# Third layer's token tiles and weights quantised in parts, shared units scaled in the split, probability rows one unit earlier

## The chip, the core and the metric

One core of a Trainium2 chip. The metric is device time in microseconds of one launch, from inputs in HBM to output in HBM. Engines: TensorE (PE; its weight loads are PEld in the profile), VectorE (DVE), ScalarE (ACT), GpSimd (POOL) and SyncE's DMA queue (SP). Each engine runs its own instructions in the order in which they are written, and waits for others through semaphores.

## What is computed

Four gated layers, each an attention onto a context of 1500 rows and then a mixture of experts, on 8 batches of 56 tokens with 256 features:

```
x = x + tanh(g_xattn[l]) * xattn_l(layernorm(x), ctx)        l = 0..3
x = x + tanh(g_ffn[l])   * ffn_l(layernorm(x))
```

The change touches the third layer's attention (l = 2) and the mixtures of l = 0 and l = 1. In the third layer the query and output projections are quantised, weights and tokens alike:

```
def _dyn_quant(x):
    s = jnp.maximum(jnp.max(jnp.abs(x), axis=-1, keepdims=True) / 127.0, EPS)
    q = jnp.clip(jnp.round(x / s), -127.0, 127.0)
...
    y = jnp.einsum('bnc,oc->bno', qx, qw) * (sx * sw[:, 0])
    return y + b
```

The second layer's mixture has shared units beside the routed ones:

```
    g = g * cw[:, :, None]
    shared = jax.nn.silu(xt @ ws1) * (xt @ ws3) @ ws2
    out = shared / (k + 1) + moe_out * (k / (k + 1))            k = 4
```

## The kernel before

Every product in f32 is made of three passes of TensorE on split operands: a rounded lead, and the rest that the lead leaves. ACT copies leads, DVE and POOL subtract for the rests. TensorE's program is one hand-written order, and so is each other engine's.

**Attention (l = 0, 2, 3).** Each of 8 batches B runs `batch(B)`, once in TensorE's program, once in ACT's and once in DVE's. Inside it TensorE interleaves the score rounds of batch B (`score_round`, L730), the turns of the eight rings of weights (`turn(B, p)`, L751), the products with the values (`values`, L769), the keys and values of batch B + 1 (L639), and at the end the head sums (`heads_to_rows`, L780 and L783). DVE takes scores out of PSUM with mask and maximum (`take_scores`, L1916), copies the middle third of every turn (`turned`, L1929), subtracts for the keys' rests (`key_rest`, L1857 for l = 0, L1860 for l = 2), takes values (L1878), and divides by the sums (`normalise`, L1941 and L1947), which writes half a token tile of `onat`. TensorE's turn p + 1 can't write the middle bank until DVE has made its copy of turn p.

After each second batch (B = 1, 3, 5) a tile of 128 tokens is whole, and DVE's `prepare_tile` follows `normalise` at once. For l = 2 it adds a row (L1824), quantises the tile in seven instructions (`fake_quantise`, L1787 to L1793) and adds the gated output row to x (L1797), nine instructions on 128x256 or less, each waiting for the one before. Tile 3 is prepared in `attention_end`. TensorE turns tiles 0 to 2 in batch 7.

In batch 7 of l = 0 DVE also runs `gather_rows` (L1809 to L1817, indices for layer 1) and `fake_quantise(w2T)` on all four weight tiles (128x1024), between the copies of turns 4 and 5.

**Mixtures.** Units of up to 128 hidden rows (27, 20, 8 and 9 of them for l = 0 to 3). TensorE at step c runs `up(c)` (12 matmuls), the unit's probability row spread over 128 partitions (`probabilities`, L1006), and `down(c - 2)` (6 matmuls). ACT makes silu, the leads of later weights and of the activation; DVE in `activate(c)` multiplies by the up half (L2180), weighs the product (L2184 for a shared unit, L2189 for a routed one, in units from `WEIGHED_FROM` on) and subtracts the lead (L2192). `SHARED` is the number of shared units, 3, 4, 0 and 1, which come first. At c = `SHARED[l]` TensorE turns the routing weights (`probabilities_to_rows`, L989) and waits until DVE has split them (`probability_rows`, L2165 and L2166). For l = 0 TensorE turns the third layer's weights in step 0 and DVE copies them out after `activate(1)` (L2210); POOL splits weights (L323) and from step 1 gathers context rows (L347).

Of the kernel before, what the change touches and what calls it, by code (L numbers as in the profile page):

```python
# [13 lines left out]
NB, NQ, QP = 8, 56, 64  # L14
TT, D, KT = 4, 256, 2
# [16 lines left out]
SHARED = [3, 4, 0, 1]  # L32
WEIGHED_FROM = [3, 0, 0, 1]
WEIGHED_BASE = [0, 24, 44, 52]
PB_BASE = [0, 24, 40, 48]
# [36 lines left out]
def flamingo_kernel(nc, A, out):  # L72
# [4 lines left out]
    with ctx:  # L77
# [13 lines left out]
        onat = sb("onat", [128, TT, D])  # L91
# [526 lines left out]
        def _(pe):  # L618
# [336 lines left out]
            def mixture(l):  # L955
# [29 lines left out]
                def probabilities_to_rows():  # L985

                    pe.wait_ge(sem("cw_ready"), l + 1)
                    for t in range(TT):
                        last = nc.tensor.transpose(P[6][0:E, 128 * t:128 * t + 128], lg[:, 9, t, 0:E], ident[:, :])  # L989
                    last.then_inc(sem("pr_psum"), 1)  # L990
                    pe.wait_ge(sem("pr_sb"), l + 1)

                def probabilities(c):

                    m, i = divmod(c, 3)
                    j = c - first
                    if l == 0 and i == 1:
                        pick = pair_pick[:, 128 * (m - 1):128 * (m - 1) + 128]
                    else:
                        e = 2 * m - 2 + i // 2 if l == 0 else j  # L1000
                        pick = picks[:, e:e + 1].broadcast_to([128, 128])
# [27 lines left out]
                for c in range(N + LAG):  # L1029
# [4 lines left out]
                    for r in (0, 1) if c == 1 else (c,) if 2 <= c < N else ():  # L1034
                        if r == first:
                            if l == 0:
# [235 lines left out]
        def _(act):  # L1272
# [213 lines left out]
            def mixture(l):  # L1486
# [41 lines left out]
                def lead(c):  # L1528
# [6 lines left out]
                    else:  # L1535
                        act.wait_ge(sem("gu_taken"), n0 + c + 1)
                    nc.scalar.activation(act_b[:, k, 0, 0:NB * NQ], sg[:, k, :], ACT.Copy).then_inc(sem("act_hi"), 1)

# [180 lines left out]
        def _(dve):  # L1719
# [86 lines left out]
            def gather_rows():  # L1806
# [10 lines left out]
                V.tensor_copy(grow[0:GR, :], gidx[0:GR, 0, :]).then_inc(sem("rows_ready"), 1)  # L1817

            def prepare_tile(l, t):

# [27 lines left out]
            def attention(l, part, groups=()):  # L1848
# [102 lines left out]
                def batch(B):  # L1951
# [5 lines left out]
                    take_scores(B, 1, 0, (1, 2, 3))  # L1957
                    turned(B, 1)
                    if more:
                        key_rest(B + 1, 0, KBANK[0])  # L1960
# [11 lines left out]
                    if B == 0 and l == 0:  # L1972
                        mean(1, 1)
                    if ends:
                        output_cols(l, 0, 3)
                    turned(B, 4)
                    if l == 0 and not more:
                        gather_rows()
                        fake_quantise(w2T).then_inc(sem("w2n_ready"), 1)
                    if more:  # L1980
# [37 lines left out]
                    normalise(B)  # L2018
                    if B % 2 and more and l:
                        prepare_tile(l, B // 2)  # L2020
# [137 lines left out]
            def mixture(l):  # L2158
# [10 lines left out]
                def activate(c):  # L2169
# [21 lines left out]
                    dve.wait_ge(sem("act_hi"), n0 + c + 1)  # L2191
                    V.tensor_tensor(act_b[:, k, 1, 0:NB * NQ], sg[:, k, :], act_b[:, k, 0, 0:NB * NQ].bitcast(F32), ALU.subtract  # L2192
                                    ).then_inc(sem("act_ready"), 1)

# [3 lines left out]
                for c in range(N):  # L2198
# [306 lines left out]
```

## Time and profile before

| | |
|---|---|
| median of 3 runs | 1675.85 us (1674.29 to 1681.8) |
| the profiled execution | 1678.25 us |
| its span, first to last instruction | 1676.1 us |
| PE busy | 1555.6 us (93%) |
| DVE busy | 1109.7 us (66%) |
| ACT busy | 955.4 us (57%) |
| POOL busy | 494.0 us (29%) |
| mean granted TensorE clock | 0.966 |

The span is one profiled execution; 2.15 us lie around it. It is read by stage: l = 0 attention ends near 392 us, its mixture near 506, the windowed attention of l = 1 near 652, its mixture near 753, attention of l = 2 near 1145, and l = 3 runs to the end.

### The profile page before, as it was taken

How to read it: one execution, taken by the hardware profiler on the slowest of the kernel's cores; microseconds unless marked ns; L12 is line 12 of the kernel's file. 1: busy time of each engine (PE TensorE's matmuls, PEld its weight loads, DVE VectorE, ACT ScalarE, POOL GpSimd, SP SyncE). 2: the span in 40 equal slices, each digit the busy share in tenths (PEclk: the TensorE clock that was granted, in tenths of full speed). 3: DMA queues.
4: the chain of work that ended last, by engine and by line, in shares of the span. 5: the costliest groups of instructions: out<-in, count | busy, mean ns of one | idle time of the engine just before them, and what ended most of it. 6: DMA issues, size and time to landing. Idle time of an engine off the chain costs nothing.

```text
span 1676.1 us, 36435 instructions
## 1 busy us (share of the span) xinstructions
PE 1555.6 (93%) x14186; PEld 1290.3 (77%) x14186; DVE 1109.7 (66%) x2625; ACT 955.4 (57%) x1597; POOL 494.0 (29%) x494
## 2 busy tenths in 40 slices
PE   5999999998998898898999999998999999999986
PEld 3788888876995567786878878776778888888865
DVE  6677777776556554556776777667566666666655
ACT  3666666654554444544665666554475566765653
POOL 1222222205547611552221212204553223442012
PEclk9999999998999998998999999997999999999988
DMA  4111111005630212321211111012120111100020
GB/s 160 43 43 43 43 43 43 2 2 148 189 82 19 56 38 109 87 73 43 65 53 42 54 55 54 2 49 90 38 75 1 39 38 39 38 2 1 2 71 26
DMA packets 40480, 87.99 MB, mean 52 GB/s; under 512 B 7720, under 2 KB 28248, under 8 KB 37112
## 3 DMA queue, kind: packets, MB, share of 16 engines
q1 hardware_dynamic: 38120, 78.96, 14.9%
q0 software_dynamic: 2192, 6.72, 1.4%
q8 instruction: 114, 1.87, 0.5%
q14 instruction: 54, 0.44, 0.1%
HBM read 85.20 MB, written 0.46 MB: 51 GB/s over the span
## 4 chain that ended last, share of the span: by engine, by line
PE 82%; DVE 9%; ACT 3%; POOL 2%; issue 2%; DMA 1%; SPq 0%; DVEq 0%; ACTq 0%; POOLq 0%
PE P L639 40%; PE P L751 16%; PE P L769 8%; PE P L730 7%; PE P L780 2%; PE P L1163 1%; PE P L1154 1%; POOL area L390 1%; PE P L1251 1%; PE P L1135 1%; PE P L1006 1%; POOL win L347 1%; PE P L963 1%; PE P L1104 1%; DVE h L1764 1%
## 5 line engine op out<-in xcount | busy, mean ns | idle before, releaser
L275 POOL TENSOR_TENSOR C<-area,C 128x750 fp32r<-128x750 f32 x92 | 167.3, 1838 | 360.6 <-ACT C L1287 360.6
L1343 ACT ACTIVATE area<-P 125x448 f32<-125x448 f32 x384 | 203.9, 542 | 102.4 <-PE P L751 101.0
L639 PE MATMUL P<-C,ws 128*128 128x500 f32 x864 | 219.2, 403 | 0.5 <-ACT SUP L1328 0.5
L639 PEld LDWEIGHTS P<-C,ws 128*128 128x128 f32 x864 | 160.7, 193 | 36.9 <-issue 7.5
L1929 DVE COPY area<-P 125x448 f32<-125x448 f32 x192 | 119.5, 623 | 92.0 <-PE P L751 91.6
L730 PE MATMUL P<-K,Qm 32*112 32x500 f32 x1728 | 141.6, 418 | 4.7 <-DVE K L1857 1.6
L639 PE MATMUL P<-ws,C 128*125 128x256 f32 x1152 | 145.6, 284 | 0.0
L639 PEld LDWEIGHTS P<-ws,C 128*125 128x125 f32 x1152 | 138.2, 186 | 7.5 <-issue 6.7
L769 PE MATMUL P<-area,v 125*32 125x112 f32 x4608 | 142.7, 264 | 0.8 <-ACT hT L1362 0.7
L769 PEld LDWEIGHTS P<-area,v 125*32 125x32 f32 x4608 | 106.8, 110 | 42.1 <-issue 17.7
L639 PE MATMUL P<-hs,wus_a 128*128 128x448 f32 x444 | 119.8, 390 | 3.7 <-POOL wus_b L323 2.7
L301 POOL TENSOR_TENSOR SUP<-tmp,SUP 128x500 fp32r<-128x500 f32 x48 | 59.7, 1263 | 179.7 <-DVE tmp L1869 179.7
L751 PE MATMUL P<-ident,Sk 112*125 112x112 f32 x768 | 102.5, 285 | 10.3 <-DVE area L1929 6.8
L751 PEld LDWEIGHTS P<-ident,Sk 112*125 112x125 f32 x768 | 93.2, 193 | 22.6 <-issue 10.4
L751 PE MATMUL P<-ident,area 112*125 112x112 f32 x768 | 100.7, 283 | 7.7 <-DVE area L1929 4.1
L1878 DVE COPY v<-P 125x512 f32<-125x512 f32 x126 | 81.9, 686 | 37.5 <-PE P L769 24.8
L751 PEld LDWEIGHTS P<-ident,area 112*125 112x125 f32 x768 | 92.0, 192 | 18.8 <-issue 11.6
L1334 ACT ACTIVATE area<-area,nm 112x1500 f32<-112x1500 f32 x64 | 98.6, 1541 | 9.4 <-DVE nm L1898 9.4
L1334 ACT ACTIVATE Sk<-Sk,nm 112x1500 f32<-112x1500 f32 x64 | 98.6, 1541 | 9.0 <-DVE nm L1898 9.0
L1322 ACT ACTIVATE K<-P,cols 128x500 fp32r<-128x500 f32 x96 | 64.6, 675 | 66.2 <-PE P L639 66.1
L730 PEld LDWEIGHTS P<-K,Qm 32*112 32x112 f32 x1728 | 68.7, 172 | 41.3 <-issue 21.7
L639 PEld LDWEIGHTS P<-hs,wus_a 128*128 128x128 f32 x444 | 89.9, 205 | 12.9 <-POOL wus_b L323 3.0
(311 smaller groups left out, 3109.6 us busy)
## 6 DMA issues: line engine op xcount, KB each, us to landing
area<-in_ctxT SPq DMA_DIRECT2D x24, 1500.0 KB, 6.6
wu<-in_up SPq DMA_DIRECT2D x37, 256.0 KB, 3.1
wu<-in_up SPq DMA_DIRECT2D x36, 192.0 KB, 2.9
maskf<-in_mask SPq DMA_DIRECT2D x16, 328.1 KB
wd<-in_down SPq DMA_DIRECT2D x37, 128.0 KB, 2.1
win<-in_wo SPq DMA_DIRECT2D x4, 512.0 KB, 4.6
wd<-in_down SPq DMA_DIRECT2D x18, 96.0 KB, 2.3
maskraw<-in_mask SPq DMA_DIRECT2D x8, 187.5 KB
```

The source lines that it names most:

```text
L275: nc.gpsimd.tensor_tensor(C[:, 1, o, c0:c0 + NCTX // 2], ctxT[:, o, c0:c0 + NCTX // 2], C[:, 0, o, c0:c0 + NCTX // 2].bitcast(F32), ALU.su ...
L301: nc.gpsimd.tensor_tensor(SUP[:, 1, o, CH * c:CH * c + CH], sup_f[:, g % 2, :], SUP[:, 0, o, CH * c:CH * c + CH].bitcast(F32), ALU.subtrac ...
L639: ins = nc.tensor.matmul(out, w(wi, k), x(xi, k), start=first and j == 0, stop=last and j == 2)
L730: last = nc.tensor.matmul(P[j][0:PR, 0:CH], Qm[r, qi, o, :], K[r, ki, o, CH * c:CH * c + CH], start=i == 0, stop=i == 2)
L751: last = nc.tensor.transpose(P[TURN[g]][0:CT, PR * j:PR * j + PR], S[n % RINGS][0:PR, c0:c0 + CT], ident[0:PR, 0:PR])
L769: last = nc.tensor.matmul(P[5][r:r + 32, c0:c0 + PR], v[0:CT, j, 32 * p:32 * p + 32], PT[0:CT, p % 2, j // 4, PR * (j % 4):PR * (j % 4) + PR],
L780: last = nc.tensor.matmul(P[5][:, 128 * k:128 * k + 128], oTs[:, k, s, :], ident2[:, 32 * s:32 * s + 128], start=s == 0, stop=s == 3)
L1322: nc.scalar.activation(dst, src, ACT.Identity, bias=cols[:, col:col + 1]).then_inc(sem("k_hi"), 1)
L1334: nc.scalar.activation(S[n % RINGS][0:PR, :], S[n % RINGS][0:PR, :], ACT.Exp, bias=nm[0:PR, p:p + 1], accum_out=rsum[0:PR, B % 2, p:p + 1] ...
L1343: nc.scalar.activation(PT[0:CT, p % 2, g, 0:4 * PR], P[TURN[g]][0:CT, 0:4 * PR], ACT.Copy).then_inc(sem("pt_act"), 1)
L1878: V.tensor_copy(v[0:CT, 2 * j:2 * j + 2, :].rearrange("p j d -> p (j d)"), P[bank][0:CT, :]).then_inc(sem("v_ready"), 1)
L1929: V.tensor_copy(PT[0:CT, p % 2, 1, 0:4 * PR], P[TURN[1]][0:CT, 0:4 * PR]).then_inc(sem("pt_dve"), 1)
```

## The change

1. The third layer's weights and the gather indices: DVE does them in parts at batches 1 to 5 of l = 0, one part per batch, ahead of the copy of turn 4 (`weights_prepared`). Batch 7 has none of it.
2. The token tiles of l = 2: `tile_lead` (row added, maximum, scale, reciprocal) stands after the copy of turn 1 in batches 2, 4 and 6, and `tile_rest` (the other four steps and the sum into x) ahead of the copy of turn 4. The call after `normalise` is left for l = 3 only.
3. Shared units of l = 1: L2184 and its semaphore go. ACT's copy of the lead has the scale 1/5, and the subtraction becomes a scalar_tensor_tensor with the same scale.
4. The routing weights are turned at step `ROWS_AT` = 2, 3, 0, 1 instead of 3, 4, 0, 1, and TensorE's wait for DVE's split moves ahead of the first `probabilities`.

```diff
-WEIGHED_FROM = [3, 0, 0, 1]
-WEIGHED_BASE = [0, 24, 44, 52]
+WEIGHED_FROM = [3, 4, 0, 1]
+WEIGHED_BASE = [0, 24, 40, 48]
+ROWS_AT = [2, 3, 0, 1]
...
                     last.then_inc(sem("pr_psum"), 1)
-                    pe.wait_ge(sem("pr_sb"), l + 1)
...
                     j = c - first
+                    if j == 0:
+                        pe.wait_ge(sem("pr_sb"), l + 1)
...
-                        if r == first:
+                        if r == ROWS_AT[l]:
...
-                    nc.scalar.activation(act_b[:, k, 0, 0:NB * NQ], sg[:, k, :], ACT.Copy).then_inc(sem("act_hi"), 1)
+                    shared = float(1.0 / (MOE[l]["K"] + 1.0)) if l == 1 and c < first else 1.0
+                    nc.scalar.activation(act_b[:, k, 0, 0:NB * NQ], sg[:, k, :], ACT.Copy, scale=shared).then_inc(sem("act_hi"), 1)
...
+            def weights_prepared(B):
+
+                if B == 1:
+                    gather_rows()
+                if B == 2:
+                    quantise_lead(w2T[:, :, :], 0, TT)
+                if B == 3:
+                    quantise_scaled(w2T[:, :, :], 0, TT)
+                if B == 4:
+                    quantise_rounded(w2T[:, :, :])
+                if B == 5:
+                    V.tensor_tensor(w2T[:, :, :], w2T[:, :, :], by_row(5, 0, TT), ALU.mult).then_inc(sem("w2n_ready"), 1)
...
                     turned(B, 1)
+                    if l == 2 and B in (2, 4, 6):
+                        tile_lead(B // 2 - 1)
...
+                    if l == 0:
+                        weights_prepared(B)
+                    if l == 2 and B in (2, 4, 6):
+                        tile_rest(B // 2 - 1)
                     if ends:
                         output_cols(l, 0, 3)
                     turned(B, 4)
-                    if l == 0 and not more:
-                        gather_rows()
-                        fake_quantise(w2T).then_inc(sem("w2n_ready"), 1)
...
-                    if B % 2 and more and l:
+                    if B % 2 and more and l == 3:
                         prepare_tile(l, B // 2)
...
-                        if c < first:
-                            last = V.tensor_scalar(sg[:, k, :], sg[:, k, :], 1.0 / (K + 1.0), None, ALU.mult)
-                        elif l == 3:
+                        if l == 3:
...
-                    if c == first:
+                    if c == ROWS_AT[l]:
                         probability_rows()
```

DVE at the border of batches 1 and 2 of l = 2, before (L1947 is `normalise`, L1824 to L1797 the tile, L1916 the score takes, L1929 the copy of turn 0):

```order
L1947 TENSOR_TENSOR onat<-P,factors 64x8x16 x2
L1824 TENSOR_TENSOR onat<-onat,rows 128x256
L1787 TENSOR_REDUCE sm<-onat 128x1
L1788 TENSOR_SCALAR sm<-sm 128x1
L1789 RECIPROCAL sm<-sm 128x1
L1790 TENSOR_TENSOR onat<-onat,sm 128x256
L1791 TENSOR_SCALAR onat<-onat 128x256
L1792 TENSOR_SCALAR onat<-onat 128x256
L1793 TENSOR_TENSOR onat<-onat,sm 128x256
L1797 SCALAR_TENSOR_TENSOR x<-rows,tg,x 128x256
L1916 ISA area,mx<-P,maskf 112x500
L1916 ISA mx 112x1
```

In the changed program (lines 50 or so further on) the tile's first four instructions stand in batch 2 behind the copy of turn 1 (L1979) and ahead of the next batch's first key rest (L1910):

```order
L1966 ISA Sk,mx<-P,maskf 112x500
L1966 ISA mx 112x1
L1979 COPY area<-P 125x448
L1858 TENSOR_TENSOR onat<-onat,rows 128x256
L1824 TENSOR_REDUCE sm<-onat 128x1
L1825 TENSOR_SCALAR sm<-sm 128x1
L1826 RECIPROCAL sm<-sm 128x1
L1910 SCALAR_TENSOR_TENSOR K<-P,cols,K 128x500
```

So the copy of turn 0 has one take ahead of it instead of nine tile instructions and one take.

TensorE in the mixture of l = 1, steps 2 to 4, before (wds are down weights, wus up weights, L989 the turn of the routing weights, L1006 the first probability row):

```order
L639 MATMUL P<-act_b,wds 128x448 x6
L639 MATMUL P<-hs,wus_b 128x448 x12
L639 MATMUL P<-act_b,wds 128x448 x6
L639 MATMUL P<-hs,wus_a 128x448 x12
L989 MATMUL P<-ident,lg 16x128 x4
L1006 MATMUL P<-pT,picks 128x448
L639 MATMUL P<-act_b,wds 128x448 x6
```

and in the changed program:

```order
L640 MATMUL P<-act_b,wds 128x448 x6
L640 MATMUL P<-hs,wus_b 128x448 x12
L990 MATMUL P<-ident,lg 16x128 x4
L640 MATMUL P<-act_b,wds 128x448 x6
L640 MATMUL P<-hs,wus_a 128x448 x12
L1008 MATMUL P<-pT,picks 128x448
```

Eighteen matmuls now stand between the turn and the row that needs DVE's split of it; before there was none.

## Rows read from the trace of the kernel before

**Rows 1.** Waits, TensorE, 760 to 1145 us: us in total, times, longest

```profile
PE P L751 <- DVE area L1929: 12.3, 3, 4.1
```

**Rows 2.** Timeline, border of batches 1 and 2, l = 2: start, us, engine, line

```profile
873.43 3.53 POOL L275 TENSOR_TENSOR C<-area,C 128x750 fp32r<-128x750 f32 x2 [0.69 <-ACT C L1287]
875.20 2.04 DVE L1824 TENSOR_TENSOR onat<-onat,rows 128x256 f32<-128x256 f32 x1
...
878.12 0.42 DVE L1790 TENSOR_TENSOR onat<-onat,sm 128x256 f32<-128x256 f32 x1
...
879.57 0.48 DVE L1797 SCALAR_TENSOR_TENSOR x<-rows,tg,x 128x256 f32<-128x256 f32 x1
...
881.36 1.75 PE L751 MATMUL P<-ident,Sk 112*125 112x112 f32 x8 [4.09 <-DVE area L1929]
```

**Rows 3.** Timeline, TensorE's last product of batches 1 to 6, l = 2

```profile
874.05 0.29 PE L783 MATMUL P<-rinv,spread 112*128 112x8 f32 x2
...
921.55 0.29 PE L783 MATMUL P<-rinv,spread 112*128 112x8 f32 x2
...
963.17 0.29 PE L783 MATMUL P<-rinv,spread 112*128 112x8 f32 x2
...
1010.61 0.29 PE L783 MATMUL P<-rinv,spread 112*128 112x8 f32 x2
...
1052.23 0.29 PE L783 MATMUL P<-rinv,spread 112*128 112x8 f32 x2
...
1101.04 0.29 PE L783 MATMUL P<-rinv,spread 112*128 112x8 f32 x2
```

**Rows 4.** Stretches, TensorE: us, busy (instructions), granted clock, DMA share, GB/s

```profile
373.00:378.00 5.00, 5.00 (x60) 0.66 0.02 5
882.00:886.00 4.00, 4.00 (x24) 0.61 0.07 30
```

**Rows 5.** Timeline, POOL and DVE, batch 3 of l = 2, which has no tile ahead

```profile
920.93 3.53 POOL L275 TENSOR_TENSOR C<-area,C 128x750 fp32r<-128x750 f32 x2 [0.69 <-ACT C L1287]
...
927.84 0.74 DVE L1860 SCALAR_TENSOR_TENSOR K<-P,cols,K 128x500 fp32r<-128x500 f32 x1 [0.90 <-ACT K L1322]
...
939.21 0.62 DVE L1929 COPY area<-P 125x448 f32<-125x448 f32 x1 [1.99 <-PE P L751]
```

**Rows 6.** Timeline, DVE, tile 3 in attention_end of l = 2

```profile
1134.19 0.68 DVE L1824 TENSOR_TENSOR onat<-onat,rows 128x256 f32<-128x256 f32 x1
```

**Rows 7.** Timeline, attention of l = 0: batch 2, then batch 7

```profile
200.02 0.62 DVE L1929 COPY area<-P 125x448 f32<-125x448 f32 x1 [2.40 <-PE P L751]
...
364.68 0.38 DVE L1809 CAST segf<-segf 128x448 f32<-128x448 int32 x1
...
366.63 1.21 DVE L1787 TENSOR_REDUCE sm<-w2T 128x4 f32<-128x1024 f32 x1
...
372.82 1.79 PE L751 MATMUL P<-ident,Sk 112*125 112x112 f32 x8 [1.98 <-DVE area L1929]
```

**Rows 8.** Timeline, mixture of l = 0, steps 1 to 5

```profile
403.06 1.27 DVE L2210 COPY w2T<-P 128x512 f32<-128x512 f32 x2
...
408.09 0.47 PE L1006 MATMUL P<-pT,picks 128*128 128x448 f32 x1 [1.35 <-DVE pT L2166]
...
416.29 0.67 PE L639 MATMUL P<-hs,wus_a 128*128 128x448 f32 x2 [2.66 <-POOL wus_b L323]
```

**Rows 9.** Line L2184: ns min/median/max, first and last start

```profile
L2184 DVE TENSOR_SCALAR sg<-sg x4: 393/990/1385, 668.1 to 682.4; 128x448 f32<-128x448 f32 x4
```

**Rows 10.** Timeline, mixture of l = 1, steps 3 to 7

```profile
674.97 2.68 PE L639 MATMUL P<-hs,wus_b 128*128 128x448 f32 x12 [1.50 <-DVE sg L2180]
...
685.96 0.74 PE L1006 MATMUL P<-pT,picks 128*128 128x448 f32 x1 [4.22 <-DVE pT L2166]
...
693.45 2.61 PE L639 MATMUL P<-hs,wus_b 128*128 128x448 f32 x12
...
697.32 2.62 PE L639 MATMUL P<-hs,wus_b 128*128 128x448 f32 x12
```

More of the change, by code:

```diff
@@ L1817, in gather_rows, with quantise_lead, by_row, quantise_scaled @@
                 V.tensor_copy(grow[0:GR, :], gidx[0:GR, 0, :]).then_inc(sem("rows_ready"), 1)
+            def quantise_lead(y, t0, t1):
+                step(V.tensor_reduce(sm[:, 4, t0:t1], y, AX.X, ALU.max, apply_absolute_value=True))
+                step(V.tensor_scalar(sm[:, 5, t0:t1], sm[:, 4, t0:t1], 1.0 / 127.0, 1e-8, ALU.mult, ALU.max))
+                step(V.reciprocal(sm[:, 6, t0:t1], sm[:, 5, t0:t1]))
+            def by_row(j, t0, t1):
+                return sm[:, j, t0:t1].rearrange("p (t o) -> p t o", o=1).broadcast_to([128, t1 - t0, D])
+            def quantise_scaled(y, t0, t1):
+                step(V.tensor_tensor(y, y, by_row(6, t0, t1), ALU.mult))
+            def quantise_rounded(y):
+                magic = 12582912.0
+                step(V.tensor_scalar(y, y, magic, magic, ALU.add, ALU.subtract))
+                step(V.tensor_scalar(y, y, 127.0, -127.0, ALU.min, ALU.max))
+            def weights_prepared(B):
[9 more added lines that the diff above has]
+                    V.tensor_tensor(w2T[:, :, :], w2T[:, :, :], by_row(5, 0, TT), ALU.mult).then_inc(sem("w2n_ready"), 1)
+            def tile_lead(t):
+                dve.wait_ge(sem("o_taken"), 8 * ATT[2] + 2 * t + 2)
+                step(V.tensor_tensor(onat[:, t, :], onat[:, t, :], rows[:, 0, :], ALU.add))
+                quantise_lead(onat[:, t:t + 1, :], t, t + 1)
+            def tile_rest(t):
+                y = onat[:, t:t + 1, :]
+                quantise_scaled(y, t, t + 1)
+                quantise_rounded(y)
+                V.tensor_tensor(y, y, by_row(5, t, t + 1), ALU.mult).then_inc(sem("o_ready"), 1)
+                step(add_gated(2, t, rows[:, 1, :]))
             def prepare_tile(l, t):
@@ L2191, in activate @@
                     dve.wait_ge(sem("act_hi"), n0 + c + 1)
-                    V.tensor_tensor(act_b[:, k, 1, 0:NB * NQ], sg[:, k, :], act_b[:, k, 0, 0:NB * NQ].bitcast(F32), ALU.subtract
-                                    ).then_inc(sem("act_ready"), 1)
+                    if l == 1 and c < first:
+                        V.scalar_tensor_tensor(act_b[:, k, 1, 0:NB * NQ], sg[:, k, :], float(1.0 / (K + 1.0)), act_b[:, k, 0, 0:NB * NQ].bitcast(F32),
+                                               ALU.mult, ALU.subtract).then_inc(sem("act_ready"), 1)
+                    else:
+                        V.tensor_tensor(act_b[:, k, 1, 0:NB * NQ], sg[:, k, :], act_b[:, k, 0, 0:NB * NQ].bitcast(F32), ALU.subtract
+                                        ).then_inc(sem("act_ready"), 1)
                 if l not in ATT:
```

## The prediction

> **What bounds the kernel now.** The page's first part shows TensorE busy for 93% of the span and its chain of work runs mostly through it, so a microsecond is won only where TensorE stands still, or runs at its lower clock after standing still. I therefore read TensorE's own waits next, stage by stage. In the attention of l = 2 the largest is three times for the copy of a turn by DVE, 12.3 us together, 4.1 us the longest [rows 1]. The timeline at one of them [rows 2] shows why: DVE works on a token tile from 875.20 to 880.05, and only then takes scores and makes the copy for which TensorE idles 4.09 us. The same pattern, a DVE block ahead of a copy, stands in batch 7 of l = 0, where TensorE idles 1.98 us [rows 7]. In the mixtures the waits are for the split routing weights (4.22 us in l = 1, 1.35 in l = 0), for DVE's product (1.50 in l = 1) and for POOL's weight split (2.66 in l = 0) [rows 8, 10]. All these are places that the change touches.
>
> **Part 1, token tiles of l = 2: removal.** The idle time alone undercounts. The time from one batch's last product to the next is 41.62 us twice (921.55 to 963.17, 1010.61 to 1052.23), and 47.50, 47.44 and 48.81 us in the three intervals that hold a tile [rows 3]. The excess over 41.62 is 5.88 + 5.82 + 7.19 = 18.9 us, against 12.3 us of idling. The rest is TensorE's clock: right after the wait at 881.36 the granted clock is 0.61 of full over 4 us of unbroken work [rows 4], so most of that stretch ran at 1.2 instead of 2.4 GHz. The even borders, where DVE has no tile, are what the odd ones become, so all 18.9 us should go. Nothing is late behind it there: the two undisturbed intervals agree to 0.01 us, as TensorE's own work would.
>
> **Part 1, what comes in.** The lead has an add, and 0.88 us for maximum, scale and reciprocal (877.24 to 878.12) [rows 2]. The add took 2.04 us at 875.20 but 0.68 in tile 3 [rows 6]; in the first case POOL's two subtractions ran from 873.43 to 876.96 [rows 2], and the add ended just after them. The new place comes later in the batch: in batch 3 POOL's subtractions end at 924.46, and the gap at the new place is the 0.90 us that ends at 927.84 [rows 5]. So I take 0.68: a lead of 1.56 us. DVE idles 0.90 us there, for ACT's key lead [rows 5]. So the key rest comes 0.66 us late. Behind it are queued three score takes and the copy of turn 2, for which TensorE's turn 3 waits. That costs between 0 and 0.66 us a batch; I take 0.3, three times 0.9 us. The rest of the tile takes 1.93 us (878.12 to 880.05) [rows 2] where DVE idles 1.99 us ahead of the copy of turn 4 [rows 5]: nothing. Net of part 1: 18.9 - 0.9 = 18.0 us; bounds 16.9 (0.66 us three times) and 18.9.
>
> The Trainium skill ("SBUF — State Buffer", Who interferes with whom) says that a DVE instruction with two SBUF inputs contends with a POOL instruction that reads SBUF, and that the later of the two is blocked until the other ends. The trace agrees with it in the 2.04 us beside 0.68. By that rule the lead would cost another 1.36 us wherever a POOL subtraction is still under way, and part 1 would give about 14 us instead of 18.
>
> **Part 2, weights of l = 0.** In batch 7 the block on DVE begins at 364.68 and TensorE gets its copy at 372.82, after 1.98 us of waiting [rows 7]. Taking it out gives at least these 1.98 us. More follows, since TensorE runs the next 5 us at a granted clock of 0.66 [rows 4], about 68% of it at the lower clock, which loses up to 1.7 us: at most 3.7. ScalarE's last exponentials become the next late thing, as turn 7 needs them; I take 3.0 us. The norm, the first leads and the loads of the mixture hang on this chain and move with it. What comes in is one part in each of batches 1 to 5. The largest, the indices, takes 1.95 us (364.68 to 366.63) [rows 7], the weights' parts 1.2 to 1.7 us (the reduction alone is 1.21 [rows 7]). They stand where DVE idles 2.40 us ahead of the copy of turn 4 [rows 7]. If that cover were gone in one batch, a late copy would hold TensorE's sixth key group by the same amount. I count nothing.
>
> **Part 3, mixture of l = 1.** TensorE starts the unit after the last disturbed one at 693.45, and from then on a unit takes 3.87 us [rows 10]. L2184 goes four times, at 393 to 1385 ns, median 990 [rows 9]. The first brings unit 0, the routing weights behind it and the product of unit 1 forward by about 0.9 us, so the step at 674.97 begins at 674.1 and 0.6 of its 1.50 us wait stays. Its wait of 4.22 us for the routing weights goes if DVE's split is in time. TensorE then does step 3 (3.87 us without its 0.2 us probability row, and with a turn of four short products, some 0.5 us: 4.2 us) and steps 4 and 5 at 3.87 us: 674.1 + 4.2 + 2 x 3.87 = 686.0, where it was 693.45. That is 7.4 us. The split ended at 685.9 before [rows 10]. It moves one DVE unit ahead, 3.9 us at TensorE's pace, and two more L2184 ahead of it go, 1.8 us at 0.9: 680.2. TensorE needs it at 674.1 + 4.2 + 2.45 for the up half = 680.8. The margin of 0.6 us is thin; I take 7.0 us, bounds 5.0 (the split 2.4 us later) and 7.4. ScalarE's scale and DVE's three-operand subtraction take the place of instructions of the same shape; a take of K with three operands in rows 5 is 0.74 us for 500 columns, so little is added.
>
> **Part 4, mixture of l = 0.** Rows one step ahead remove the 1.35 us wait at 408.09, but the turn now needs the banks that DVE's copy of the third layer's weights frees at 403.06 + 1.27 = 404.33 [rows 8]. Without the wait TensorE was at the turn's end at 406.74. Ahead of that lie the turn (0.5 us), twelve up matmuls and six down ones (a unit's 3.87 us [rows 10] are 19 matmuls of 0.204, so 2.45 and 1.22), and it would come to the turn at 402.5. A new wait of some 1.9 us takes the old one's place, with down(0) behind it. Both lie ahead of the wait that ends last: POOL's split, for which TensorE stood 2.66 us until 416.29 [rows 8], and which POOL reaches after eight gathers that nothing in the change moves. So the waits up to 416.29 were 4.0 us in sum and stay so. I count 0; bounds -1 and +1.7 us, as the clock can fall at another place. For l = 2 and l = 3 the order is as before.
>
> **Sum.** 18.0 + 3.0 + 7.0 + 0 = 28.0 us. The profiled execution took 1678.25 us with a span of 1676.1; it would become 1650.25. It stands 2.4 us above the median of the runs, 1675.85, so the median becomes 1647.9 us, 1.7% faster. The bounds of the parts, all to one side, give gains of 22.9 (16.9 + 2.0 + 5.0 - 1) to 31.7 us (18.9 + 3.7 + 7.4 + 1.7): 1644.2 to 1653.0.
>
> **Rivals.** (a) *The split is late in l = 1.* L2184 is slow because POOL's splits run beside it [rows 9]; the subtraction that takes over the scale can be held in the same way, and the routing weights' chain of small steps too. Then TensorE keeps about 4 us of the waits and the time is 1652. For: the thin margin. Against: one DVE instruction fewer per unit.
>
> (b) *The lower clock stays.* If the stretches at 1.2 GHz have to do with more than the waits ahead of them, the idling goes and they stay: 18.9 - 12.3 = 6.6 us in l = 2 and about 2 in l = 0 and l = 1, so 1656.5. Against: the undisturbed intervals agree to 0.01 us [rows 3]. The Trainium skill ("TensorE: Matmul & The Clock Gate", What's actually happening) says that the point at which the clock changes varies, since the gate looks at activity by a window that runs freely. By the trace the same wait of 4.1 us cost 5.8 to 7.2 us, so a new short wait can cost its double or nothing.
>
> (c) *The wait comes back inside the even batches.* If POOL holds the lead's add, the lead is 2.92 us in a gap of 0.90, TensorE waits 2.0 us at turn 3 and pays the clock once more, 1.8 us: 3 x 3.8 = 11.4 instead of 0.9, so 1658.4. Against: POOL's context work ends before.
>
> (d) *Slower than before.* The change puts eleven blocks into gaps: five in l = 0 and six in l = 2. The forecast gain is spent when they cost 28.0 / 11 = 2.5 us each, which needs every block to be late by about 1.5 us and the clock to fall after it. With 3.5 us each they cost 38.5 us and the time is about 1686. The mechanism is DVE held by POOL in every gap; against it speak the gaps of 1.99 and 2.40 us [rows 5, 7], which are as long as the blocks.
>
> (e) *Nothing moves*, because the odd borders wait for something else behind the tile: within 8 us of before. Against: the even borders show no such wait.
>
> **How the numbers follow.** Forecast 0.73, (a) 0.13, (b) 0.06, (c) 0.04, (d) 0.02, (e) 0.02. The time is that of the forecast, 1647.9. The range from 1642 to 1657 holds the forecast's bounds with 2 us of spread from run to run, (a), and (b): 0.9 of the cases less their own error. A measurement of this kernel tells about 0.5%, 8.4 us, from no change. Faster by more than that: forecast, (a), (b) and (c), 0.96. Same: (e), 0.02. Slower: (d), 0.02.
>
> **What would show it.** In l = 2 the intervals between the last products of batches should be 41.6 to 42.1 us throughout, with no TensorE wait above 0.7 us for the copy L1979 there. In l = 0 the 1.98 us wait should be gone and the mixture begin 3 us earlier relative to the start. In l = 0's mixture a new wait of about 1.9 us should stand ahead of L990, and the wait for POOL's split should still end it. In l = 1 there should be no wait of TensorE at the first probability row, and unit 6, which began at 693.45, should stand 7 us nearer to unit 0. I am wrong if even batches of l = 2 show a new wait with the clock down behind it, if the split of l = 1 is still waited for, or if the clock is down where TensorE has not idled.

## The result and the profile after

| | before | changed |
|---|---|---|
| median | 1676.94 us (4 runs, 1674.29 to 1681.8) | 1648.18 us (4 runs, 1643.98 to 1650.32) |
| ratio, 95% interval | | 0.9825 [0.9806, 0.9845] |
| profiled execution, its span | 1678.25, 1676.1 us | 1649.48, 1647.3 us |
| PE busy | 1555.6 us (93%) | 1547.8 us (94%) |
| DVE busy | 1109.7 us | 1100.3 us |
| mean granted clock | 0.966 | 0.970 |

The change makes the kernel 1.75% faster, and the time lies 0.3 us from the predicted 1647.9. A fourth run of the kernel before moved its median from 1675.85 to 1676.94 us, so the gain is 28.8 us where 28.0 were predicted. A total can be right by errors that cancel, so it is read by stage. Each stage is read from one profiled execution of each kernel. The page first: the chain that ended last is still TensorE's.

```profile
PE 86%; DVE 7%; ACT 4%; issue 2%; POOL 1%; DMA 0%; SPq 0%; DVEq 0%; ACTq 0%; POOLq 0%
```

TensorE's waits in the attention of l = 2, same stretch as [rows 1] (us in total, times, longest). The copy of a turn, 12.3 us before, is gone from the top, and no other wait has grown into its place:

```profile
PE P L651 <- DVE onat L1796: 3.4, 1, 3.4
PE P L627 <- DVE h L1767: 1.8, 2, 0.9
PE P L752 <- ACT area L1345: 1.5, 2, 1.0
```

The last product of batches 0 to 6 there, timeline of TensorE, answering [rows 3]:

```profile
821.92 0.29 PE L784 MATMUL P<-rinv,spread 112*128 112x8 f32 x2
863.57 0.29 PE L784 MATMUL P<-rinv,spread 112*128 112x8 f32 x2
905.36 0.29 PE L784 MATMUL P<-rinv,spread 112*128 112x8 f32 x2
946.98 0.29 PE L784 MATMUL P<-rinv,spread 112*128 112x8 f32 x2
988.76 0.29 PE L784 MATMUL P<-rinv,spread 112*128 112x8 f32 x2
1030.38 0.29 PE L784 MATMUL P<-rinv,spread 112*128 112x8 f32 x2
1072.38 0.29 PE L784 MATMUL P<-rinv,spread 112*128 112x8 f32 x2
```

The intervals are 41.65, 41.79, 41.62, 41.78, 41.62 and 42.00 us, 250.46 in sum. Before, the same six were 268.96 us. So this stage gave 18.5 us, with 18.0 predicted. Of these, 0.3 us lie in the first interval (41.97 before), which holds no tile and which the change doesn't touch; the three that held a tile gave 18.2. DVE's timeline in batch 2 shows the lead of the tile at its new place:

```profile
868.34 0.62 DVE L1979 COPY area<-P 125x448 f32<-125x448 f32 x1
868.87 0.41 DVE L1858 TENSOR_TENSOR onat<-onat,rows 128x256 f32<-128x256 f32 x1
869.32 0.42 DVE L1824 TENSOR_REDUCE sm<-onat 128x1 f32<-128x256 f32 x1
869.77 0.15 DVE L1825 TENSOR_SCALAR sm<-sm 128x1 f32<-128x1 f32 x1
869.96 0.16 DVE L1826 RECIPROCAL sm<-sm 128x1 f32<-128x1 f32 x1
870.16 0.74 DVE L1910 SCALAR_TENSOR_TENSOR K<-P,cols,K 128x500 fp32r<-128x500 f32 x1
```

The add takes 0.41 us where it took 2.04 in [rows 2], and the whole lead 1.3 us (868.87 to 870.16) in a gap of about 0.9. It sticks out by 0.4 us, and the three even batches exceed 41.62 by 0.17, 0.16 and 0.38 us.

TensorE's waits in the mixture of l = 0, timeline, answering [rows 8]:

```profile
398.46 0.60 PE L990 MATMUL P<-ident,lg 128*16 128x128 f32 x4 [1.03 <-DVE w2T L2265]
...
411.14 0.68 PE L640 MATMUL P<-hs,wus_a 128*128 128x448 f32 x2 [2.69 <-POOL wus_b L324]
```

As forecast, the wait for the routing weights' split is replaced by one for DVE's copy of the third layer's weights, and POOL's split still ends last. The copy's wait was 1.03 us instead of the 1.9 I had worked out.

In the mixture of l = 1 the wait of 4.22 us is gone. DVE ends its split (L2219) at 676.75, and TensorE comes to the row at 677.90 without waiting:

```profile
676.14 0.61 DVE L2219 TENSOR_TENSOR pT<-P,pT 16x448 fp32r<-16x448 f32 x1
```
```profile
677.90 0.37 PE L1008 MATMUL P<-pT,picks 128*128 128x448 f32 x1
...
683.18 2.60 PE L640 MATMUL P<-hs,wus_b 128*128 128x448 f32 x12
```

Unit 6 begins 23.50 us behind unit 0 (659.68 to 683.18), where it was 30.39 (663.06 to 693.45, [rows 10]): 6.9 us. Unit 3 still waits a little for DVE's product, 0.25 us where it was 1.50:

```profile
671.27 1.06 PE L640 MATMUL P<-hs,wus_b 128*128 128x448 f32 x4 [0.25 <-DVE sg L2233]
```

The account, each stage as the distance between the same two instructions of TensorE in both traces:

| stretch | before | after | gain | predicted |
|---|---|---|---|---|
| start to the end of batch 0, l = 0 (not changed) | 99.15 | 96.03 | 3.1 | 0 |
| l = 0, batches 1 to 6 (five parts added) | 249.70 | 249.78 | -0.1 | 0 |
| l = 0, batch 7 | 32.88 | 29.37 | 3.5 | 3.0 |
| end of it to the last down products, l = 0 | 123.25 | 123.11 | 0.1 | 0 |
| from there to the routing scores of l = 1 (not changed) | 154.65 | 157.95 | -3.3 | 0 |
| mixture of l = 1, routing scores to output turn | 92.19 | 85.30 | 6.9 | 7.0 |
| l = 2, batches 1 to 6 | 268.96 | 250.46 | 18.5 | 18.0 |

The remaining stretches, all of unchanged code, agree within 0.3 us. Two stages that nobody touched moved by 3.1 and -3.3 us and cancelled by luck. That is the clock: in the first stage its granted mean was 0.97 before and 1.00 in the changed kernel, in the second 0.98 and 0.95, and TensorE's waits of more than 0.5 us in the second agree to 0.1 us. The last section shows two of the places. For the same reason a whole time can't tell an effect of 1 to 3 us in this kernel. The experiments below are read by stage, and their medians stand beside it.

How far one stage can be trusted differs too. The mixture of l = 1 took 84.65 to 85.30 us in the nine kernels that have the change in it. The mixture of l = 0, from the start of unit 0 to the turn of the output, took 112.89 to 115.77 us in the seven that have the changed code there, by where the clock fell.

### The profile page after: what moved, and what is told of

It reads as the page before. It is cut to its first block, busy times and chain, and to the rows that moved or that the text cites. A ratio compares the mean times of both kernels' runs of the same rounds, so it can differ in the third digit from the quotient of the medians.

```text
span 1647.3 us, 36434 instructions
## 1 busy us (share of the span) xinstructions
PE 1547.8 (94%) x14186; PEld 1283.8 (78%) x14186; DVE 1100.3 (67%) x2621; ACT 955.0 (58%) x1597; POOL 495.0 (30%) x494
## 4 chain that ended last, share of the span: by engine, by line
PE 86%; DVE 7%; ACT 4%; issue 2%; POOL 1%; DMA 0%; SPq 0%; DVEq 0%; ACTq 0%; POOLq 0%
PE P L640 42%; PE P L752 17%; PE P L770 8%; PE P L731 7%; PE P L781 2%; PE P L1106 1%; PE P L1165 1%; PE P L1137 1%; PE P L1156 1%; PE P L1253 1%; PE P L1008 1%; PE P L964 1%; PE P L662 1%; PE P L1099 1%; DVE h L1767 1%
## 5 line engine op out<-in xcount | busy, mean ns | idle before, releaser
L640 PE MATMUL P<-C,ws 128*128 128x500 f32 x864 | 214.2, 396 | 0.5 <-ACT SUP L1330 0.5
L640 PEld LDWEIGHTS P<-C,ws 128*128 128x128 f32 x864 | 157.2, 188 | 36.1 <-issue 7.5
L1979 DVE COPY area<-P 125x448 f32<-125x448 f32 x192 | 119.6, 623 | 84.7 <-PE P L752 84.2
L752 PEld LDWEIGHTS P<-ident,area 112*125 112x125 f32 x768 | 90.0, 188 | 15.1 <-issue 11.6
L1966 DVE CUSTOM_DVE_ANT_0 area<-P,maskf 112x500 f32<-112x500 f32 x132 | 86.1, 674 | 17.2 <-PE P L731 14.4
```

What stands on the lines that cost most here:

```text
L640: ins = nc.tensor.matmul(out, w(wi, k), x(xi, k), start=first and j == 0, stop=last and j == 2)
L752: last = nc.tensor.transpose(P[TURN[g]][0:CT, PR * j:PR * j + PR], S[n % RINGS][0:PR, c0:c0 + CT], ident[0:PR, 0:PR])
L1966: V.tensor_tensor_reduce(dst, src, maskf[0:PR, B % 2, CH * c:CH * c + CH], 1.0, -3.0e38, ALU.add, ALU.max, mx[0:PR, p, c:c + 1]).then_inc( ...
L1979: V.tensor_copy(PT[0:CT, p % 2, 1, 0:4 * PR], P[TURN[1]][0:CT, 0:4 * PR]).then_inc(sem("pt_dve"), 1)
```

## The experiments

All are made from the changed kernel. The kernel before ran beside them at 1675.81 to 1678.55 us median.

**Token tiles undone.** The two calls in the even batches go, and `prepare_tile` follows `normalise` again.

```diff
-                    if l == 2 and B in (2, 4, 6):
-                        tile_lead(B // 2 - 1)
...
-                    if l == 2 and B in (2, 4, 6):
-                        tile_rest(B // 2 - 1)
...
-                    if B % 2 and more and l == 3:
+                    if B % 2 and more and l:
                         prepare_tile(l, B // 2)
```

> The changed kernel with the token tiles of l = 2 prepared whole after batches 1, 3 and 5 again, all else as changed. Theory (each part is worth the excess of its own stage): the three intervals between last products grow from 41.8 to 42.0 back to 47.4 to 48.8 us, and the time is 1648.2 + 18.5 = 1666.7 us. Rival (the stretches of lower clock are not caused by the three waits): only the 12.3 us of idling come back, 1660.5 us, and the intervals are 45.7 us.

1666.1 us (1661.06 to 1669.62), ratio 0.9929 [0.9899, 0.9958]. The intervals of l = 2 become 41.64, 48.76, 41.64, 48.05, 41.62 and 47.51 us, 269.2 in sum, 18.8 more than in the changed kernel. The three waits are back, and with them the clock. TensorE's waits and, below, a stretch behind the first wait (us, busy, granted clock):

```profile
PE P L752 <- DVE area L1979: 12.3, 3, 4.1
```
```profile
870.00:874.00 4.00, 4.00 (x22) 0.50 0.00 0
```

So 6.5 of the 18.8 us are not idle time but what full work at 1.2 GHz cost. It differs from wait to wait: over the 8 us behind the three waits of 4.1 us the granted clock is 0.61, 0.71 and 0.79 here, and the intervals exceed 41.62 by 7.1, 6.4 and 5.9 us; in the kernel before it is 0.79, 0.79 and 0.60, and they exceed it by 5.9, 5.8 and 7.2. Each excess is the wait and the share of the 8 us that the clock took, within 0.2 us. Part 1 carries 18.2 us by the trace of before and 18.8 by this one, and the rival that the lower clock stays has fallen.

**Lead of the tiles at the old border.** Only `tile_lead` moves back, directly behind `normalise` of batches 1, 3 and 5.

```diff
-                    if l == 2 and B in (2, 4, 6):
-                        tile_lead(B // 2 - 1)
...
+                    if B % 2 and more and l == 2:
+                        tile_lead(B // 2)
```

> Against the changed kernel: the lead of each token tile of the third layer (add, maximum, scale, reciprocal) stands directly behind the division by the sums in batches 1, 3 and 5, where it was before the change; the rest of the tile stays in the even batches, ahead of the copy of turn 4. It tells how a wait is priced and whether the place in the batch matters or only the length of the block. Theory (POOL's subtractions hold the add there, 2.04 us instead of 0.68, and the clock falls after the wait): the block is 2.92 us instead of the 4.85 us of the kernel before, so TensorE waits 4.09 - 1.93 = 2.16 us for the copy of turn 0, and with the clock at the price of before (18.9 us of interval for 12.3 us of idling, 1.54) each of the three intervals is 41.62 + 3.3 = 44.9 us; about +10 us in all against the changed kernel, 1658. Rival A (a wait of 2.2 us is too short for the clock to fall): intervals of 43.8 us, +6 us, 1654. Rival B (the length of the block alone decides, the add is not held: 1.56 us): wait of 0.8 us, intervals of 42.4 us, +2 us, 1650.

1653.41 us (1648.1 to 1656.2), ratio 0.9843 [0.9808, 0.9878]. Timeline of POOL, DVE and TensorE at the first border:

```profile
861.04 3.53 POOL L276 TENSOR_TENSOR C<-area,C 128x750 fp32r<-128x750 f32 x2 [0.68 <-ACT C L1289]
...
862.81 2.04 DVE L1858 TENSOR_TENSOR onat<-onat,rows 128x256 f32<-128x256 f32 x1
...
867.00 1.12 PE L752 MATMUL P<-ident,Sk 112*125 112x112 f32 x8 [2.13 <-DVE area L1979]
```
```profile
867.00:871.00 4.00, 4.00 (x55) 1.00 0.70 297
```

The add is 2.04 us again, beside POOL's two subtractions and ending just after them, and 0.41 us six microseconds later, with POOL idle. So the place costs 1.6 us. The Trainium skill ("SBUF — State Buffer", Who interferes with whom) describes such blocking between DVE with two SBUF inputs and POOL; the trace agrees by these two numbers. The wait is the predicted 2.1 us, three times. But the clock stayed at 1.00 behind all three, and the intervals are 43.94, 43.94 and 43.96 us, which is rival A's 43.8. Rival A's reason, that a wait of 2.2 us is too short for the clock to fall, doesn't hold as a rule: in the next run it falls behind 1.99 us. My theory priced a wait at 1.54 times its length whatever its length; here 2.13 us cost 2.3, while in the run above 4.09 cost 5.9 to 7.1.

**Weights of l = 0 undone.** Indices and weights return to batch 7.

```diff
-                    if l == 0:
-                        weights_prepared(B)
...
                     turned(B, 4)
+                    if l == 0 and not more:
+                        gather_rows()
+                        fake_quantise(w2T).then_inc(sem("w2n_ready"), 1)
```

> The changed kernel with the gather indices and the quantising of the third layer's weights in batch 7 of l = 0 again. Theory: TensorE's wait of 2.0 us for the copy of turn 5 returns, the interval from batch 6 to batch 7 is 32.9 instead of 29.4 us, and the time is 1648.2 + 3.5 = 1651.7 us. Rival (the parts in batches 1 to 5 cost as much as they save): 1648.2 us, with the intervals of batches 1 to 5 below 41.6 us.

1651.77 us (1647.02 to 1662.1), ratio 0.9828 [0.9794, 0.9862]. The interval of batch 7 is 32.89 us against 29.37, the wait is back, and the clock behind it is 0.66 as in [rows 4]:

```profile
373.64 1.59 PE L752 MATMUL P<-ident,Sk 112*125 112x112 f32 x8 [1.99 <-DVE area L1979]
```
```profile
374.00:379.00 5.00, 5.00 (x68) 0.66 0.01 2
```

That is 3.5 us. 2.0 are the wait, the clock behind it costs up to 1.7 (0.34 of 5 us), and two smaller waits, told of below, take 0.2 back. The batches 1 to 5 take the same 41.6 us with and without their part, so the parts are free.

**Mixture of l = 1, its two halves undone.** Each alone, then both. Rows at step 4 again is one number; the shared scale is L2184 put back and the scale of ACT and DVE taken out.

```diff
-ROWS_AT = [2, 3, 0, 1]
+ROWS_AT = [2, 4, 0, 1]
```
```diff
-                    shared = float(1.0 / (MOE[l]["K"] + 1.0)) if l == 1 and c < first else 1.0
...
+                        if c < first:
+                            last = V.tensor_scalar(sg[:, k, :], sg[:, k, :], 1.0 / (K + 1.0), None, ALU.mult)
```

The rows alone:

> The changed kernel with the routing weights of l = 1 turned at step 4 again, the shared units still scaled in the split. Theory (the two halves of the change in l = 1 each shorten the same wait): DVE must make its two instructions after TensorE's turn, so at least the 1.35 us wait of l = 0 comes back at the first probability row, 1.5 to 3 us in all: 1649.7 to 1651.2. Rival (the scaling alone had removed the wait): 1648.2. Rival (the earlier turn alone did): the whole 6.9 us come back, 1655.1.

The shared scale alone:

> The changed kernel with L2184 back, the shared units of l = 1 scaled by an instruction of their own on DVE, the routing weights still turned at step 3. Theory: 0.9 us come back at unit 3, and the split is 2 to 3 us later, of which 0.6 us were free: TensorE waits 1.5 to 2.5 us for it, and the time is 1648.2 + 3 = 1651 us. Rival (only the earlier turn mattered): 1648.2 us and no wait at the first probability row.

Both:

> Against the changed kernel: both parts on the second layer's mixture are undone, the shared units' scaling in an instruction of its own and the routing weights turned at step 4. From the first product of the routing scores to the turn of the output that stage took 92.19 us before the change, 85.30 us in the changed kernel, 86.88 us with the rows alone undone and 87.16 us with the scaling alone undone. Theory (the two share their gain: either of them alone brings DVE's split of the routing weights most of the way, so each undone alone costs 1.6 to 1.9 us and both together 6.9): 91.5 to 92.5 us, with a wait of 4 us at the first probability row; the whole 1655. Rival (the effects are independent, and the rest of the 6.9 us came from the clock): 85.3 + 1.6 + 1.9 = 88.8 us, with a wait of 2.7 us or less.

| undone | median | wait at the row | routing scores to output turn |
|---|---|---|---|
| nothing | 1648.18 | none | 85.30 |
| rows | 1649.49 (1649.26 to 1653.87) | 1.35 | 86.88 |
| shared scale | 1645.88 (1645.38 to 1648.91) | 1.31 | 87.16 |
| both | 1654.16 (1650.27 to 1661.2) | 4.21 | 92.26 |

The ratios to the kernel before are 0.9832 [0.9802, 0.9861], 0.9801 [0.9775, 0.9827] and 0.9862 [0.9832, 0.9891]. The wait with both undone, from TensorE's timeline:

```profile
689.45 0.74 PE L1008 MATMUL P<-pT,picks 128*128 128x448 f32 x1 [4.21 <-DVE pT L2218]
```

The two halves are not additive. Each undone alone costs 1.6 and 1.9 us, together 7.0. Both stand clear of the 84.65 to 85.30 us that the stage takes in the nine kernels with both halves in it. Either half brings the split most of the way, and what is left is a wait of 1.3 us. From the shared scale alone I had expected a wait of 1.5 to 2.5 us and a cost of about 3, and got 1.31 and 1.9. The run with the scale undone is even the faster by its median, which is the clock of other stages and shows how little a whole time tells here.

**Rows of l = 0 undone.** `ROWS_AT[0]` is 3 again.

```diff
-ROWS_AT = [2, 3, 0, 1]
+ROWS_AT = [3, 3, 0, 1]
```

> Against the changed kernel: in the mixture of the first layer the routing weights are turned at step 3 again instead of step 2. Theory (POOL's weight split ends last in these steps, as I predicted): the wait of 1.0 us ahead of the turn for DVE's copy of the third layer's weights goes, a wait of 1.2 to 1.5 us at the first probability row comes in its place, the wait for POOL's split stays between 2.4 and 2.8 us and ends at the same distance from the start of the mixture, within 0.3 us; the stage from the first layer's last head sum to the turn of its output takes 123.1 us as in the changed kernel, within 1 us, and the whole is 1648. Rival (the wait for the split only looks as if it covered the others): the stage is longer by the 1.35 us wait and its clock, 2 us or more.

1649.08 us (1646.38 to 1658.09), ratio 0.9841 [0.9802, 0.988]. TensorE's waits in the mixture of l = 0:

```profile
PE P L640 <- POOL wus_b L324: 2.4, 1, 2.4
...
PE P L1008 <- DVE pT L2219: 1.4, 1, 1.4
```

The waits are those predicted, and the stage takes 122.8 us (375.33 to 498.11) against 123.1. One point missed: POOL's wait ended 23.1 us behind the start of unit 0, not 24.9 as in the changed kernel. In this run TensorE got its full clock back earlier in unit 0, and POOL, which starts its gathers when the first units' splits are done, was earlier by as much. Then the clock fell behind POOL's wait (0.57 from 409 to 413) and took it back. So the agreement within 0.3 us comes from two clock losses of equal size, and it is less sharp than it looks, as this stage spreads by 2.1 us over the seven kernels with the same code in it.

**Gathers spread.** To lay part 4 bare, POOL's eight gathers stand one each at steps 3 to 10 instead of four each at steps 1 and 2.

```diff
-                    if c in (1, 2):
-                        gather(c - 1)
+                    if 3 <= c < 11:
+                        gather((c - 3) // NGT, ((c - 3) % NGT,))
...
-            def gather(b):
+            def gather(b, pieces=range(NGT)):
...
-                for t in range(NGT):
+                for t in pieces:
```

> Against the changed kernel: the eight gathers of context rows in the mixture of the first layer, which POOL does in two lots of four at steps 1 and 2, stand one each at steps 3 to 10. It tells what the wait of 2.69 us for POOL's split is worth and whether the gathers make it. Theory: the gathers hold the split; spread over the steps they fit beside POOL's splits, the wait goes, nothing else is late, and the stage from the first layer's last head sum to the turn of its output takes 2.7 us less, 3.5 us less if a lower clock stood behind the wait: 1645. Rival A (POOL has no room: each gather holds its step's split): the wait breaks into several of 0.3 to 1 us at steps 4 to 11 and the stage is within 1 us of the changed kernel. Rival B (the gathered rows are then late for the second layer's windowed attention): a wait of TensorE or VectorE at the start of that attention, 1 us or more, and the gain is lost.

The same with `ROWS_AT[0]` = 3:

> Against the run with the gathers spread: the routing weights are turned at step 3 of the first layer's mixture instead of step 2. It tells what part 4 of the change is worth once POOL's split is not in the way. Theory (it was hidden behind the split and is now laid bare): the wait of 1.35 us at the first probability row is back and the wait of 1.0 us for DVE's copy of weights is gone, so the stage is 0.3 to 1 us longer than with the turn at step 2. Rival A (the two waits are worth the same, each ends at DVE's copies and splits, which do not move): equal within 0.2 us. Rival B (the wait for the copy costs more than the one that it replaces): the stage is shorter by 0.5 us or more.

And two runs in which DVE copies the third layer's weights behind unit 0 (`c == 0` in place of `c == 1`), with the gathers spread and without:

```diff
-                    if l == 0 and c == 1:
+                    if l == 0 and c == 0:
                         dve.wait_ge(sem("w2T_psum"), 1)
```

> Against the run with the gathers spread: DVE copies the third layer's weights out of PSUM behind its work on unit 0 instead of unit 1 (the turn of the routing weights stays at step 2). From the start of unit 0 to the turn of the output the mixture of the first layer took 112.42 us with the gathers spread, 111.26 us with the turn at step 3 besides, 114.38 us in the changed kernel. Theory (the wait of 2.46 us ahead of the turn comes from that copy's place alone; the routing weights and the product of unit 1, which now come 1.28 us later, have room): no wait of 0.5 us or more of TensorE in steps 0 to 8, and 109.3 to 110.5 us for that stretch; the whole 1639. Rival A (what moves back by 1.28 us is waited for instead): a wait of 1 us or more at the turn or at the down products of unit 1, stretch of 111 us or more. Rival B (POOL's splits alone set the pace of the first steps): stretch as with the gathers spread, within 0.5 us.

> Against the changed kernel, the gathers where they are: the same move of DVE's copy of the third layer's weights. Theory (what I predicted of part 4: POOL's split behind the eight gathers ends last, so a wait ahead of it is free): the wait of 1.0 us at the turn goes, the wait for POOL's split grows by about as much, and the stretch from the start of unit 0 to the turn of the output stays at 114.4 us within 0.7; the whole 1648. Rival (the waits add up): 113 us or less.

From the start of unit 0 to the turn of the output, with TensorE's waits of 0.5 us or more up to step 8:

| kernel | median | stretch | waits |
|---|---|---|---|
| changed | 1648.18 | 114.38 | 1.03 copy, 2.69 POOL |
| rows at step 3 | 1649.08 | 114.09 | 1.43 rows, 2.36 POOL |
| copy behind unit 0 | 1645.06 (1644.05 to 1646.64) | 113.88 | 0.57 POOL, 2.88 POOL |
| gathers spread | 1641.67 (1640.49 to 1653.35) | 112.42 | 2.46 copy |
| spread, rows at step 3 | 1642.04 (1640.55 to 1643.37) | 111.26 | 1.35 rows |
| spread, copy behind unit 0 | 1640.57 (1638.3 to 1644.47) | 109.61 | none |

Ratios of the last four: 0.9818 [0.979, 0.9847], 0.9799 [0.9752, 0.9846], 0.9779 [0.9751, 0.9807], 0.9794 [0.9767, 0.982]. TensorE's timeline with the gathers spread, and its clock behind the wait:

```profile
398.72 0.60 PE L990 MATMUL P<-ident,lg 128*16 128x128 f32 x4 [2.46 <-DVE w2T L2265]
```
```profile
399.00:403.00 4.00, 4.00 (x15) 0.58 0.55 215
```

These stretches can only be compared where the clock had the same history, since the same code gave 112.89 to 115.77 us. Four of the seven kernels with the changed code have the clock down behind POOL's wait (0.57 to 0.69 over 4 us) and take 115.65 to 115.77; the changed kernel and one other have it at 1.00 there and take 114.4. In both groups TensorE starts unit 0 at 0.50 to 0.52 over 5 us. The seventh, with the tiles undone, has 0.70 there, then 2.43 us of wait for the copy with 0.63 behind it, none for POOL, and takes 112.89.

With the gathers in two lots, taking the copy's wait away gives 0.5 us against the changed kernel, with the same clock history: POOL's split ends last, as predicted of part 4. With them spread, POOL is not waited for at all. I had expected the stage to become 2.7 us shorter by that, and it became 2.0 shorter. Its like by the clock is the run with the tiles undone (0.71 at the start of unit 0, 0.62 behind the copy's wait), and against that the spread gathers gave 0.5 us.

With the gathers spread, the turn at step 2 looks like a small loss: 112.42 against 111.26 us with the turn at step 3. My theory had it the other way, since I took 1.0 us for the wait ahead of the turn, where it was 2.46. But the clock was back earlier in the one (0.71) than in the other (0.50), so TensorE came earlier to a copy that was no earlier, and the clock then fell behind the wait, which cost up to 1.5 us (0.38 of 4). Without that fall the stretch would be 110.9 us by this estimate, and the turn at step 2 no loss. Which step is better there stays open.

The copy ends at a time of its own: the turn starts 12.04 to 12.43 us behind unit 0 in eight kernels, while the wait ahead of it was 1.02 to 2.46 us, by how fast TensorE had come there. With the copy moved behind unit 0 and the gathers spread, TensorE has no such wait, and the stretch is 4.8 us shorter than in the changed kernel, the shortest of all and 3.3 us below the lowest of the seven. Here the clock history is the changed kernel's (0.50, then 0.93 over 5 us), so most of this gain is the waits', which are 3.9 us in the changed kernel, the one of 0.19 us for POOL two units earlier included. That kernel has the lowest median too, but by whole times its interval overlaps that of the changed kernel, 0.9825 [0.9806, 0.9845]; it is the stage that shows the gain.

## Why the prediction was right, and where not

- *What bounds the kernel, and the price of a disturbed border.* Right. Reading the intervals between last products instead of the idle time gave 18.9 us for removal and 18.0 net. The three intervals gave 18.2 net; undoing the part costs 18.8, as the clock was down for longer behind its three waits than before the change.
- *Part 1, what comes in.* 0.9 us was taken and 0.7 measured. The reason was right: POOL is done by then. The add is shorter than the row that I took (0.41 instead of 0.68), and the 2.0 us of wait per batch of rival (c) did not occur.
- *Part 2.* 3.5 us, where I took 3.0 in bounds of 2.0 to 3.7. The wait was 1.98 us and the clock's loss up to 1.7, as taken, and ScalarE's exponentials did take something back: at the last turn TensorE waits for them for 0.56 us, with the granted clock at 1.00 from 369 to 373. What the sum lacked is another wait in batch 7, for DVE's score takes ahead of the tokens' turn (L650), which went from 1.36 to 1.01 us and is 1.36 again with the weights undone. Why was not tested. The five parts in batches 1 to 5 cost nothing, as said.
- *Part 3.* 6.9 us against 7.0. The split was due at 680.2 where TensorE needed it at 680.8; brought to the changed kernel's time by the 3.4 us between the starts of unit 0, that is 676.8 and 677.4, and it came at 676.75 and 677.90. Rival (a) did not occur, though its mechanism is real: L2184 took 0.39 us where POOL was idle and 0.94 to 1.39 beside its subtractions, and the subtraction that took over the scale took 0.63 us twice and 0.94 and 1.06 beside POOL. It wasn't enough to make the split late. The 7.0 was 7.4 by the sum, shaded, and the sum's first step was off: unit 3 was to begin 11.0 us behind unit 0 (674.1 less 663.06) and began 11.6 behind it (671.27 less 659.68). DVE's product was in time, better than taken (0.25 us of wait, not 0.6), but the 24 matmuls of units 0 and 1 took 7.51 us instead of 6.59, with the granted clock at 0.50 and 0.80 over the first two stretches of 4 us where it had been 0.54 and 1.00. From unit 3 to unit 6 it took 11.9 us, as worked out. The sum also hides that the 4.22 us wait was not all: the clock was 0.62 over the 6 us behind it before, which is another 2.3 us or so.
- *Part 4.* The net of 0 held, and its reason in most traces. The term that was mis-sized is the new wait, 1.9 us forecast and 1.03 found. I had TensorE at the turn 10.6 us behind the start of unit 0 (402.5 less 391.89), as the trace of before has it; it came there after 11.2 us (398.46 - 1.03 - 386.20), because it stayed at the lower level longer (granted clock 0.50 from 386 to 391). In two runs with the clock back earlier the wait was 2.4 us. One of them, with the tiles undone, had none for POOL, whose gathers began 10.0 us behind unit 0 instead of 11.8. So "POOL ends last" holds in six of the seven kernels with this code, not in each. By unit 0's start the changed kernel is 1.0 us shorter than the one before (114.38 and 115.39), but that one has the clock down behind POOL's wait (0.68), as the four kernels at 115.7 have.
- *What would make it wrong.* "The clock is down where TensorE has not idled" came near to true: in code that the change doesn't touch, the clock was down behind a wait of 1.45 us that had cost nothing of it before. The clock cost as much in one stage as it gave in another. The prediction has no term for it beyond 2 us of spread from run to run; had the two not cancelled, the time would have been 3 us off with every part right.
- *Rivals (d) and (e)* fell: in the batches that took the eleven blocks TensorE has no wait of 0.25 us or more, and the disturbed intervals went.

## What to carry to other kernels

Price a wait by the distance between two landmarks of the bounding engine, disturbed against undisturbed, and put the work into the undisturbed place only after looking at what the neighbour engine does there. Judge the parts of a change by stage distances too: the medians here could not tell a part worth 2 us from one worth nothing. See first how far the stage spreads with its code unchanged, and compare traces in which the clock fell at the same places. Where several waits stand ahead of a later one, look for what ends last; here neither it nor the one ahead of it was worth much alone (0.5 us for the copy, 0.5 to 2.0 for the gathers), and both together 4.8.

## What the runs showed of the hardware that was not expected

The granted clock doesn't follow from the length of the wait. The same instructions behind the same two waits of 1.61 and 1.45 us, in the windowed attention's start, before:

```profile
521.25 0.70 PE L639 MATMUL P<-qch,wch_hi 96*128 96x512 f32 x2 [1.45 <-ACT mkv L1567]
...
522.71 0.62 PE L639 MATMUL P<-qch,wch_hi 96*128 96x512 f32 x2
```

and in the changed kernel:

```profile
514.55 0.71 PE L640 MATMUL P<-qch,wch_hi 96*128 96x512 f32 x2 [1.45 <-ACT mkv L1570]
...
516.76 1.05 PE L640 MATMUL P<-qch,wch_hi 96*128 96x512 f32 x2
```

Two products take 0.62 us at the upper level and 1.05 at the lower. The stretch from 515 to 519 has a granted clock of 0.57 there, from 521 to 525 it is 1.00 before. The first batch of l = 0 shows the reverse, again with nothing changed in the code, which is where the 3.1 us came from. Before:

```profile
56.37 2.83 PE L751 MATMUL P<-ident,area 112*125 112x112 f32 x12 [2.49 <-ACT area L1343]
```

and changed:

```profile
55.70 1.53 PE L752 MATMUL P<-ident,area 112*125 112x112 f32 x12 [2.48 <-ACT area L1345]
```

Collected from the traces: behind the six waits of 4.1 us and the two of 4.2 us it fell each time (0.60 to 0.79 over 8 us behind the six, 0.62 and 0.57 over 6 us behind the two); behind waits of 2.0 to 2.7 us it fell in some cases (1.99, 2.36, 2.46, 2.49, and 2.66 us in [rows 8], with 0.68 from 416 to 420) and not in others (2.13, 2.48 us); behind the two of 1.6 and 1.5 us it fell in one kernel and not in the other. The wait of 2.69 us for POOL's split stands at the same place in the changed kernel and in the run with the lead at the old border. Their stretches from 411 to 415, in this order:

```profile
411.00:415.00 4.00, 3.86 (x19) 1.00 0.60 167
```
```profile
411.00:415.00 4.00, 4.00 (x14) 0.66 0.60 168
```

The Trainium skill ("TensorE: Matmul & The Clock Gate", What's actually happening) says that the point of the change varies because the gate's window runs freely; equal waits with unequal clocks agree with that. What decides the single case was not tested.
